# Down-projection codes minus zeros, built by accumulating transfers

### Which function is being tuned?

```python
def dequantize(imatrix, scales, zeros, group_size, out_dtype):
    rs = jnp.repeat(scales, group_size, axis=0)
    rz = jnp.repeat(zeros, group_size, axis=0)
    return ((imatrix.astype(rs.dtype) - rz.astype(rs.dtype)) * rs).astype(out_dtype)
...
gate = jax.nn.silu(jnp.dot(x, gate_proj))
up = jnp.dot(x, up_proj)
return jnp.dot(gate * up, down_proj)
...
x = x + _L0_ffn_ref(_L0_cond_ref(x, ...), ...)      # attention-mixed 32x32 weights, then this layer
x = x + _L1_ffn_ref(_L1_cond_ref(x, ...), ...)      # grouped convolution, then linear with LoRAs
```

### Which lines change?

The 14 down tiles are no longer built by ScalarE and TensorE. VectorE writes the negated zeros of all tiles also to `part` in float; SyncE stores the down rows of it to a scratch in DRAM; GpSimd issues five transfers that broadcast them over the 128 partitions of `wd`, in parts of 1, 2, 3, 4 and 4 tiles, and then five that add the integer codes onto them. The down codes no longer pass through the 8 slots, which now hold 4 tiles of gate and up. The ring has no banks for them any more.

```diff
+DOWN_PARTS = ((0, 1), (1, 3), (3, 6), (6, 10), (10, 14))
...
-    start_codes = [(it, kind) for it in range(AHEAD) for kind in range(3)]
+    start_codes = [(it, kind) for it in range(AHEAD) for kind in range(2)]
...
+    down_minus = nc.dram_tensor("down_minus", (IT, 512), F32, kind="Internal").ap()
...
     # SyncE, between load_codes(1) and the load of conv
+            sp.wait_ge(negated, 1)
+            sp.dma_start(down_minus, part[2 * IT:3 * IT, 0, :]).then_inc(scratch_in, 16)
...
     # TensorE
-                if kind == 2:
-                    pe.wait_ge(down_float, it + 1)
-                    pe.matmul(t, identr[:, :], wd_v[:, it, :, :].rearrange("p a b -> p (a b)"),
-                              start=True, stop=False)
...
                     if u < IT:
-                        is_freed(pe, "zero", it, 2)
+                        n = [a <= it < b for a, b in DOWN_PARTS].index(True)
+                        pe.wait_ge(down_codes[n], 16)
...
     # ScalarE: two operations of each down tile
-                act.activation(wd_v[:, it, :, :].rearrange("p a b -> p (a b)"),
-                               stage(n), ACT.Copy).then_inc(down_float, 1)
...
-                act.activation(wd_v[:, it, :, :].rearrange("p a b -> p (a b)"), bank("zero", it, 2),
-                               ACT.Copy).then_inc(freed["act"], 1)
...
     # GpSimd, after its memsets
+            pool.wait_ge(scratch_in, 16)
+            for n, (i, j) in enumerate(DOWN_PARTS):
+                pool.dma_start(wd_v[:, i:j, :, :].rearrange("p t c m -> p t (c m)"),
+                               down_minus[i:j, :].unsqueeze(0).to_broadcast([P, j - i, 512])).then_inc(down_zero[n], 16)
+
+            def add_codes(n):
+
+                i, j = DOWN_PARTS[n]
+                pool.wait_ge(down_zero[n], 16)
+                pool.dma_start(wd_v[:, i:j, :, :].rearrange("p t c m -> p t (c m)"),
+                               codes.rearrange("(t k) p n -> k p t n", k=3)[2][:, i:j, :],
+                               accum_op=ALU.add).then_inc(down_codes[n], 16)
+
             is_freed(pool, "att")
...
             bias(pool, 0)
             bias_lo(pool, 0)
+            add_codes(0)
+            add_codes(1)
             pool.wait_ge(agg_ready, 1)
...
                 # at the end of the mixing weights of each block 1, 2, 3
                 pool.wait_ge(agg_ready, tb + 1)
+                add_codes(tb + 1)
...
     # VectorE
+            dve.tensor_scalar(part[:, 0, :], zeros_i, -1.0, None, ALU.mult).then_inc(negated, 1)
```

More of the change, by code:

```diff
@@ L94, in zero @@
     def zero(it, kind):
-        add("act" if kind == 2 else "dve", "zero", it, kind)
-    start_codes = [(it, kind) for it in range(AHEAD) for kind in range(3)]
+        add("dve", "zero", it, kind)
+    start_codes = [(it, kind) for it in range(AHEAD) for kind in range(2)]
     def codes(n):
@@ L112, in ring_order @@
         codes(1)
-    codes(3 * AHEAD)
+    codes(2 * AHEAD)
     second = second_layer()
@@ L125, in ring_order @@
                 add("act" if g == 0 else "dve", "up", u, g)
-                if g in (1, 2) and prep:
-                    zero(u + AHEAD, g)
+                if g == 1 and prep:
+                    zero(u + AHEAD, 1)
             if u >= LAG:
@@ L248, in ffn_block_kernel @@
         zeros_ready = sem("zeros_ready")
-        down_float = sem("down_float")
+        negated = sem("negated")
+        scratch_in = sem("scratch_in")
+        down_zero = [sem(f"down_zero{n}") for n in range(len(DOWN_PARTS))]
+        down_codes = [sem(f"down_codes{n}") for n in range(len(DOWN_PARTS))]
         warm = sem("warm")
@@ L312, in load_codes @@
             def load_codes(it):
-                for n in range(3 * it, 3 * it + 3):
+                for n in range(2 * it, 2 * it + 2):
                     if n >= SLOTS:
[L315 to L320, removed]
+                        is_freed(sp, "zero", *divmod(n - SLOTS, 2))
+                    sp.dma_start(stage(n), codes[3 * it + n % 2]).then_inc(codes_in[n % SLOTS], 16)
             def load_rows(tb):
@@ L340, in _ @@
                 if tb == TB - 1:
-                    sp.wait_ge(down_float, IT)
                     is_freed(sp, "zero", IT - 1, 1)
@@ L375, in spread_zeros @@
                 t = claim("zero", it, kind)
-                if kind == 2:
-                    pe.wait_ge(down_float, it + 1)
-                    pe.matmul(t, identr[:, :], wd_v[:, it, :, :].rearrange("p a b -> p (a b)"),
-                              start=True, stop=False)
                 r = kind * IT + it
                 pe.matmul(t, identr[:, r:r + 1].to_broadcast([P, P]), zeros_r,
-                          start=(kind < 2), stop=True).then_inc(filled, 1)
+                          start=True, stop=True).then_inc(filled, 1)
             def mix(tb, c):
@@ L609, in scale_down @@
                                scale=sd[:, c, u % IT:u % IT + 1]).then_inc(freed["act"], 1)
-            def down_to_float(it):
-                n = 3 * it + 2
-                act.wait_ge(codes_in[n % SLOTS], 16 * (n // SLOTS + 1))
-                act.activation(wd_v[:, it, :, :].rearrange("p a b -> p (a b)"),
-                               stage(n), ACT.Copy).then_inc(down_float, 1)
-            def keep_down(it):
-                is_filled(act, "zero", it, 2)
-                act.activation(wd_v[:, it, :, :].rearrange("p a b -> p (a b)"), bank("zero", it, 2),
-                               ACT.Copy).then_inc(freed["act"], 1)
             def place_blocks(tb):
@@ L703, in _ @@
                     act.activation(silu_warm[:, :], blocks[0:1, 0, 0:1], ACT.Silu).then_inc(warm, 1)
[L704 to L707, removed]
                 elif kind == "att":
@@ L724, in _ @@
                     scale_down(u - LAG, 0)
-                if u + AHEAD < IT:
-                    down_to_float(u + AHEAD)
                 if 1 <= u <= UNITS:
@@ L732, in _ @@
                     scale_down(u - LAG, 1)
-                if u + AHEAD < IT:
-                    keep_down(u + AHEAD)
                 if tb + 1 < TB and it == MIX_AT:
@@ L850, in split_codes @@
                 is_filled(dve, "zero", it, kind)
-                n = 3 * it + kind
+                n = 2 * it + kind
                 dve.wait_ge(codes_in[n % SLOTS], 16 * (n // SLOTS + 1))
-                if it == IT - 1 and kind == 1:
-                    is_filled(dve, "zero", IT - 1, 2)
                 dve.tensor_tensor(wgu_v[:, it, kind, :, :].rearrange("p a b -> p (a b)"),
@@ L959, in _ @@
             dve.tensor_copy(identr[:, :], ident).then_inc(zeros_ready, 1)
+            dve.tensor_scalar(part[:, 0, :], zeros_i, -1.0, None, ALU.mult).then_inc(negated, 1)
             for (kind, *at), _ in ring[:place["gate", 0, 0]]:
-                if kind == "zero" and at[1] < 2:
+                if kind == "zero":
                     split_codes(*at)
```

### What did one profiled run look like?

One profiled execution on the slowest core, in us unless ns is written; L12 is line 12 of the kernel. 1 busy time (PEld: TensorE's weight loads), 2 busy tenths in 40 slices (PEclk: granted clock), 3 DMA queues, 4 the chain that ended last, 5 costly groups with the idle time before them and its releaser, 6 DMA issues.

```text
span 492.8 us, 6894 instructions
## 1 busy us (share of the span) xinstructions
PE 477.1 (97%) x2165; PEld 385.8 (78%) x2165; DVE 388.4 (79%) x592; ACT 269.6 (55%) x472; POOL 323.9 (66%) x262
## 2 busy tenths in 40 slices
PE   4799999999999999999999999999999999999997
PEld 3678888878887888887788888888788777887875
DVE  3499999989999889999898999999965443543331
ACT  4567787656657665666766656666646321312110
POOL 1878897669999878999977999999859200000000
PEclk9999999999999999999999999999999999999999
DMA  8464553340000001000003000000002010010112
GB/s 324 152 213 130 170 171 109 150 170 2 1 1 1 2 7 80 0 2 0 0 3 132 40 0 1 1 2 1 2 27 85 1 43 33 32 44 22 44 46 82
DMA packets 10691, 28.64 MB, mean 58 GB/s; under 512 B 1184, under 2 KB 1312, under 8 KB 9248
## 3 DMA queue, kind: packets, MB, share of 16 engines
q1 hardware_dynamic: 10512, 27.95, 15.9%
q10 hardware_dynamic: 144, 0.26, 0.1%
HBM read 24.01 MB, written 4.19 MB: 57 GB/s over the span
## 4 chain that ended last, share of the span: by engine, by line
PE 90%; POOL 4%; issue 2%; DVE 2%; ACT 1%; DMA 1%; ACTq 0%; POOLq 0%; DVEq 0%
PE psum L408 37%; PE psum L420 19%; PE psum L500 9%; PE psum L443 7%; PE psum L395 3%; PE psum L509 2%; PE psum L488 2%; PE psum L381 2%; PE psum L453 1%; PE psum L463 1%; PE psum L473 1%; PE psum L431 1%; POOL hid L780 1%; POOL acc L774 1%; PE psum L393 1%
## 5 line engine op out<-in xcount | busy, mean ns | idle before, releaser
L408 PE MATMUL psum<-mixed,wgu 128*128 128x512 f32 x896 | 245.4, 392 | 0.2 <-DVE wgu L899 0.2
L869 DVE SCALAR_TENSOR_TENSOR acc<-psum,kc,acc 128x512 f32<-128x512 f32 x336 | 234.7, 743 | 3.3 <-PE psum L408 2.6
L408 PEld LDWEIGHTS psum<-mixed,wgu 128*128 128x128 f32 x896 | 166.9, 188 | 36.0 <-DVE wgu L899 0.6
L792 POOL TENSOR_TENSOR resid<-resid,part 128x512 f32<-128x512 f32 x112 | 145.0, 1294 | 5.0 <-ACT part L608 4.9
L420 PE MATMUL psum<-hid,wd 128*128 128x512 f32 x448 | 138.0, 392 | 1.4 <-POOL hid L780 1.4
L596 ACT ACTIVATE acc<-psum,kc 128x512 f32<-128x512 f32 x112 | 76.6, 684 | 79.4 <-PE psum L408 73.2
L774 POOL TENSOR_TENSOR acc<-acc 128x512 f32<-128x512 f32 x56 | 73.3, 1310 | 42.2 <-ACT acc L586 41.2
L420 PEld LDWEIGHTS psum<-hid,wd 128*128 128x128 f32 x448 | 83.5, 188 | 21.1 <-DVE acc L869 3.2
L880 DVE SCALAR_TENSOR_TENSOR resid<-psum,kc,resid 128x512 f32<-128x512 f32 x112 | 82.9, 742 | 1.2 <-PE psum L420 1.2
L608 ACT ACTIVATE part<-psum,kc 128x512 f32<-128x512 f32 x112 | 76.1, 680 | 1.6 <-PE psum L420 1.5
L780 POOL TENSOR_TENSOR hid<-acc,hid 128x512 fp32r<-128x512 f32 x56 | 72.5, 1295 | 0.7 <-ACT hid L601 0.7
(11 more groups left out here) (105 smaller groups left out, 337.8 us busy)
## 6 DMA issues: line engine op xcount, KB each, us to landing
load<-codes SPq DMA_DIRECT2D x22, 256.0 KB, 3.4
resid<-codes SPq DMA_DIRECT2D x20, 256.0 KB, 2.9
load<-x_rows SPq DMA_DIRECT2D x4, 1024.0 KB, 6.1
resid<-x_phase SPq DMA_DIRECT2D x4, 1024.0 KB, 5.0
out<-part SPq DMA_DIRECT2D x16, 256.0 KB, 2.0
load<-k_raw SPq DMA_DIRECT2D x1, 1024.0 KB, 4.8
load<-lora_a SPq DMA_DIRECT2D x1, 1024.0 KB, 6.9
load<-lora_b SPq DMA_DIRECT2D x1, 1024.0 KB, 4.7
```

The costliest lines, as they stand in the source:

```text
L408: last = pe.matmul(t, wgu_v[:, it, kind, g, :], mixed_v[:, tb % 2, half, g, :], start=(half == 0), stop=(half == 1))
L792: pool.tensor_tensor(r, r, part[:, n % 3, :].rearrange("p (b o) -> p b o", b=BB), ALU.add).then_inc(added, 1)
L869: dve.scalar_tensor_tensor(a, bank(name, u, g), sgu[:, u % IT, kind, g:g + 1], a, ALU.mult, ALU.add).then_inc(freed["dve"], 1)
```

### What were the times without the change?

| | before |
|---|---|
| time, median of 3 runs (lowest to highest) | 494.44 us (494.41 to 494.78) |
| profiled execution, its time | 494.52 us |
| profiled execution, its span | 492.8 us |
| TensorE busy | 477.1 us (97%) |
| VectorE busy | 388.4 us (79%) |
| ScalarE busy | 269.6 us (55%) |
| GpSimd busy | 323.9 us (66%) |
| granted TensorE clock, mean | 0.999 of full speed |
| moved by DMA | 28.64 MB |

### What happened to the run time?

The edit cost 1.8% of the run time.

The changed kernel took 503.44 us (median of 4 runs, 502.72 to 504.05) against 494.61 us before on the same chip: 8.8 us more, a ratio of 1.0179 with a 95% interval of 1.0167 to 1.0191.

The account below looks back on a forecast made before the run. VectorE was taken to bound units 0 to 13. Broadcasts 3.3 us late, plus accumulations 4.8 less 0.8, less 1.0 gained, made 6.3 us of loss; the forecast was 500.5 us, range 493.5 to 509.

Parts of the forecast that it names:

- VectorE sets the pace where the codes are prepared, so freeing TensorE there counts nothing: Loop, units 0 to 13: VectorE bounds them at 6.5 us each, so less work on TensorE and ScalarE gains 0 us.
- 1.0 us gained ahead of the loop, from the two matmuls between the mixing tiles: Prologue: without the matmul pair at 18.46 us between two mixing tiles, and its twin, 1.0 us is gained.
- Five broadcasts before the bias, 0.95 us each, 3.3 us late: Prologue, GpSimd: five broadcasts ahead of the bias product wait for a store, about 10.5 us, and end at 15.3 us.
- Five accumulations, 4.8 us, less 0.8 us to spare: GpSimd, ahead of the first product: five accumulating transfers add 4.8 us; the third unit needs the result, about 0.8 us spare.

### Why was the prediction right in its direction and wrong in several of its terms?

The main cause: the change puts ten transfer issues, and waits for their data, on GpSimd ahead of its first product (gate times up of the first unit), on which the first down tile waits. So that product begins at 40.92 us and not at 31.43, 9.5 us late, and TensorE stands still for 10.60 us. A kernel that had only idle memsets on GpSimd at the same place, with nothing else of the change, started its first product 7.7 us late and took 504.27 us against 494.53.

The prediction said 500.5 us, range 493.5 to 509, slower at 75%; measured were 503.44. Step by step:

- **VectorE sets the pace where the codes are prepared, so freeing TensorE there counts nothing.** Right for the plain units: they take 6.46 us in both traces (46.52 to 52.99 us before, 64.13 to 70.59 after, first down tile to first down tile). Wrong for three of the four units that also mix the next block. Two shrank from 7.57 to 7.06 us, where VectorE had waited 0.35 us for ScalarE, and in the third a wait of VectorE of 2.00 us on TensorE's last spread of zeros vanished. With the freed work taken away, GpSimd untouched and the down weights left out, the kernel took 491.43 us, 3.1 us less than before; the kernel with idle memsets, which keeps that work, got nothing back in these units. The step that failed is that freeing TensorE and ScalarE in the loop counts nothing: it read one stretch, 45 to 85 us, and took it for all 14 units.
- **1.0 us gained ahead of the loop, from the two matmuls between the mixing tiles.** The size was right, 1.15 us at the start of the loop in that same run, but not its worth: GpSimd's chain of mixing weights did not move, its first product stayed at 31.44 us, and the first down tile at 34.85 us. That chain, not TensorE, then set the third unit: TensorE waited 1.73 us there.
- **Five broadcasts before the bias, 0.95 us each, 3.3 us late.** Mis-sized. The five took 2.88 us together, 0.6 us each, and the bias product began 2.1 us late. It then took 1.04 us where it had taken 2.08, which no term foresaw, and the first mixing matmul came 1.1 us late. The scratch landed at 11.1 us, where 10.5 was estimated.
- **Five accumulations, 4.8 us, less 0.8 us to spare.** Mis-sized, and the largest error. The five took 6.0 us (0.90, 1.22 and three times 1.30), the first two also waited 2.2 us for the broadcasts' data, and there was at most 0.1 us to spare: in the kernel before, the first down matmul began at 34.85 us, 0.1 us after GpSimd's low part of the hidden tile was done. From the end of the bias to the first product the delay grew by 8.4 us, and the first product itself, begun before the last issue's record ended, was recorded for 1.77 us instead of 1.29. With three of these transfers moved into the loop, behind the first product, the kernel took 498.59 us, 4.85 us less than with all five ahead of the product.
- **Not in the sum: the clock.** After the stop TensorE ran at half clock until about 49 us. The lag of its first down matmul is 9.95 us and that of VectorE's first down tile of the next unit 11.15 us (57.67 against 46.52), so the restart costs 1.2 us; with the idle memsets it was 2.1 us. That the clock is the reason is read from the windows; no run kept it up through a stop.

Added up: 9.95 + 1.2 late, 3.2 back in the units 8 to 11, which leaves 7.9 us at VectorE's tile at 111.77 us (103.85 before). At the end of the first layer the lag is 8.2 us, in the span 8.0; the medians of the runs differ by 8.8. The 0.3 us between 7.9 and 8.2 was not traced. That the sum of the forecast, 6.3 us of loss, came within 3 us of the 8.8 is partly luck, from errors that cancel in part: too much for the broadcasts, 1.0 us gained ahead of the loop that did not count, too little for the accumulations (4.0 us against 8.4 and 0.5), and the return and the clock both left out.

Transfers as a cause of their own are small here. The 3.7 MB more that are moved cost no time that a run shows: they also move in the kernel that took 498.59 us, and the sum above leaves 0.3 us untraced. The 2.2 us of waiting for the broadcasts' data, in the trace of the kernel after, is the one part in which they are seen to act.

### What carries over to other kernels?

A transfer issued by GpSimd costs GpSimd its own time at the place of the issue, here 0.6 us for a broadcast and 0.9 to 1.3 us for an accumulation. Before work is moved there, look for the first result that others need from that engine and count every issue ahead of it; what is only needed units later belongs behind it.

A stretch in which one engine never waits says nothing of its neighbours with other work in them: read each kind of unit by itself, and the last one of a phase above all, where buffers are handed over. Here that one unit held 2.00 us of waiting.

### What did the runs show that was not expected?

- The stop costs more than its length. TensorE's granted clock fell to 0.50 (1.2 GHz) in each of the three kernels in which it stood still for 6.7 to 10.6 us, and stayed there for some us after it had work again. The kernel with idle memsets lost 9.7 us to 7.7 us of delay. The Trainium skill, in "TensorE: Matmul & The Clock Gate", section "Wait — 56ns, not 53.3ns?", gives 426.7 ns from start to start for 512 columns at 1.2 GHz and 215.7 ns at 2.4. The trace of the kernel after agrees, with two matmuls in the 0.86 us from 45.78 to 46.64 us, 430 ns each, and 23 in the 5 us from 50 to 55 us, 217 ns each.
- An accumulating transfer keeps GpSimd longer than a broadcast to the same tiles, 1.30 us against 0.6, and beyond two tiles its issue hardly grows: 0.90 us for one, 1.22 for two, 1.30 for three and for four. Why was not tried.
- GpSimd's multiplications right after an issue for three or four tiles are recorded as 2.85 and 2.89 us instead of some 2.35, and start before the issue's record ends. Each round of mixing weights with an issue took 6.2 to 6.6 us (21.59 to 27.83, to 34.42, to 40.92 us), against about 5.1 before, so what counts for the next start is about 1.4 us a round.
